# Top-k attention: both norms from one statistic on GpSimd, inner scale and bias in the film weights, 32-row score products, the choice at the end of VectorE's step

## What was changed

GpSimd adds two constants to one variance and takes both reciprocal roots at once, then writes the first norm's values and, from the same input, the inner norm's. VectorE no longer writes the first norm, and GpSimd negates the maxima. ScalarE copies the first norm's values where it scaled them. The inner norm's gain and bias go into the film weights once, ahead of the steps. ScalarE lays the keys down in one copy in place of four masked ones, and the scores are eight products of 32 rows in place of two of 128. Sums and reciprocals of a tile come after the first round of the next. The film product, its copy and the modulation of a tile come one step later than before.

```diff
+    def rstd(e, t, s):
+        two, rs = k.veps[:, 0, 2 * s:2 * s + 2], k.rstd[:, 0, 2 * s:2 * s + 2]
...
+        nc.gpsimd.tensor_tensor(two, k.mv[:, 0, s, 1:2].to_broadcast([P, 2]), k.eps2[:], ALU.add).then_inc(ln_ve_done.sem, 1)
...
+        nc.gpsimd.tensor_tensor(rs, two, k.half[:, 0:2], ALU.pow).then_inc(ln_rstd_done.sem, 1)
+    def norm(e, t, s):
...
+        nc.gpsimd.tensor_scalar(k.xn[:, s, 0, :], k.x[:, t, :], k.mv[:, 0, s, 0:1], k.rstd[:, 0, 2 * s:2 * s + 1],
+                                ALU.subtract, ALU.mult).then_inc(ln_out_done.sem, 1)
+        nc.gpsimd.tensor_scalar(XS[:, t, :], k.x[:, t, :], k.mv[:, 0, s, 0:1], k.rstd[:, 0, 2 * s + 1:2 * s + 2],
+                                ALU.subtract, ALU.mult).then_inc(b_out.sem, 1)
-    def keep_u(e, t, s):
...
-    def rstd_u(e, t, s):
...
-    def norm_in(e, t):
...
+    def negate_max(e, t, s):
+        e.wait_ge(tk.sem, tk.at(16 * t + 2))
         e.nop(nofuse=True)
+        nc.gpsimd.tensor_scalar(nm[:, s, :], m8[:, 0, :, 0], -SCALE, None, ALU.mult).then_inc(nm_done.sem, 1)
     def pool_step(e, t, s):
         o = 1 - s
+        negate_max(e, t, s)
         if more(t, 1):
             mask_scores(e, t + 1, o)
-        if more(t, 2):
-            keep_u(e, t + 2, s)
-        if more(t, 2):
-            norm_in(e, t + 2)
+        if more(t, 3):
+            norm(e, t + 3, o)
         if more(t, 2):
             e.wait_ge(v_full.sem, v_full.at(t + 1))
             e.nop(nofuse=True)
             ctx_copy(t + 2, s)
-        if more(t, 4):
-            rstd(e, ln_sems, t + 4, s, 0)
-            e.wait_ge(b_out.sem, b_out.at(t + 3))
-            rstd_u(e, t + 4, s)
-        if not (isinstance(t, int) and t == 0):
-            modulate(e, t - 1, o)
         if isinstance(t, int) and t < route.PAIRS:
             route.pool_pair(e, t)
+        if not (isinstance(t, int) and t < 2):
+            modulate(e, t - 2, s)
+        if more(t, 4):
+            rstd(e, t + 4, s)
...
+        V.scalar_tensor_tensor(wf[:, 0:D], wf[:, 0:D], once, gain, ALU.mult, ALU.mult)
...
     def topk_round(e, t, s, r):
...
-        if r == 0:
-            V.tensor_scalar(nm[:, s, :], m8[:, 0, :, 0], -SCALE, None, ALU.mult).then_inc(nm_done.sem, 1)
     def dve_step(e, t, s):
...
         topk_round(e, t, s, 0)
+        if not (isinstance(t, int) and t == 0):
+            head_sums(e, t - 1, o)
...
         topk_round(e, t, s, 1)
-        if more(t, 3):
...
-            norm_a(e, t + 3, o)
...
+    def head_sums(e, t, s):
+        V = nc.vector
         e.wait_ge(sel_done.sem, sel_done.at(t + 1))
+        e.nop(nofuse=True)
         V.tensor_reduce(sums[:, s, :], EX[:, s, :, :], AX.X, ALU.add).then_inc(n_step.sem, 1)
...
     def act_keys(e, t, s):
         e.wait_ge(k_full.sem, k_full.at(t + 1))
-        for h in range(H):
-            last = nc.scalar.activation(kbd[:, s, :, h, :], ps[:, 2, 0:P].rearrange("p (b j) -> p b j", b=2), ACT.Copy,
-                                        scale=head_of[:, h:h + 1])
-        last.then_inc(k_laid.sem, 1)
+        nc.scalar.copy(kT[:, s, :], ps[:, 2, 0:P]).then_inc(k_laid.sem, 1)
...
     def act_step(e, t, s):
...
-        if film:
-            act_scale(e, t - 1, o)
+        if not (isinstance(t, int) and t < 2):
+            act_film(e, t - 2, s)
         if more(t, 2):
             e.wait_ge(xt_full.sem, xt_full.at(t + 3))
             nc.scalar.copy(k.xnT[:, s, 0:P], ps[:, 0, 0:P]).then_inc(xt_laid.sem, 1)
             act_keys(e, t + 2, s)
-        if film:
-            e.wait_ge(a_full.sem, a_full.at(t))
-            nc.scalar.copy(aT[0:CTX, o, :], ps[0:CTX, 5, 0:P]).then_inc(a_laid.sem, 1)
+        if chosen:
+            act_scale(e, t - 1, o)
+        if more(t, 2):
+            act_query(e, t + 2, s)
         e.wait_ge(nm_done.sem, nm_done.at(t + 1))
         for h in range(H):
             last = nc.scalar.activation(EX[:, s, h, :], W[:, s, h, :], ACT.Exp, bias=nm[:, s, h:h + 1], scale=SCALE)
         last.then_inc(e_done.sem, 1)
-        if film:
-            e.wait_ge(c_full.sem, c_full.at(t))
-            nc.scalar.copy(cT[:, o, :], ps[:, 6, 0:P]).then_inc(cT_laid.sem, 1)
-        if more(t, 2):
-            act_query(e, t + 2, s)
+        if chosen:
+            act_turned(e, t - 1, o)
         if more(t, 3):
-            act_norm_u(e, t + 3, o)
-        if film:
-            act_film(e, t - 1, o)
+            act_keep_u(e, t + 3, o)
+        if chosen:
+            act_context(e, t - 1, o)
...
     def pe_scores(e, t, s):
...
         for b in range(2):
-            last = T.matmul(ps[64 * b:64 * b + 64, 3, 0:H * CTX], qT[:, s, 64 * b:64 * b + 64], flat(kbd[:, s, b, :, :]), start=True, stop=True)
+            toks = slice(64 * b, 64 * b + 64)
+            for h in range(H):
+                rows = slice(DH * h, DH * h + DH)
+                last = T.matmul(ps[toks, h, SC:SC + CTX], qT[rows, s, toks], kT[rows, s, toks], start=True, stop=True)
         last.then_inc(s_full.sem, 1)
...
     def pe_step(e, t, s):
...
         last.then_inc(v_full.sem, 1)
+        if not (isinstance(t, int) and t < 2):
+            pe_film_bias(e, t - 2)
+            pe_film(e, t - 2, s)
         if more(t, 2):
             pe_turn(e, t + 2, s)
             pe_keys(e, t + 2, s)
-        if film:
-            pe_film_bias(e, t - 1)
+        if more(t, 2):
+            pe_query(e, t + 2, s)
+        if chosen:
             pe_attn(e, t - 1, o)
             pe_context(e, t - 1, o)
-        if more(t, 2):
-            pe_query(e, t + 2, s)
-        if film:
-            pe_film(e, t - 1, o)
```

More of the change, by code:

```diff
@@ L132, in allocate @@
     k.eps = k.sb("eps", [P, GT])
+    k.eps2 = k.sb("eps_of_two_norms", [P, 2])
     k.xn = k.sb("xn", [P, 2, GT, D])
@@ L210, in pool @@
         e.wait_ge(zero.sem, zero.at(6))
+        nc.gpsimd.memset(k.eps2[:, 0:1], EPS).then_inc(zero.sem, 1)
+        nc.gpsimd.memset(k.eps2[:, 1:2], EPS * EPS / (1.0 + EPS)).then_inc(zero.sem, 1)
+        e.wait_ge(zero.sem, zero.at(8))
     def turn(n, bank):
@@ L1427, in attention_ssm @@
     mg = cv.f32(1)
-    head_of = cv.f32(H)
     first_row = k.ssm.t2[:].rearrange("p a c n -> p (a c n)")[:, 0:P]
@@ L1437, in attention_ssm @@
     qT = cv.f32(2, P)
-    kbd = cv.f32(2, 2, H, CTX)
+    kT = cv.f32(2, P)
     W = cv.f32(2, H, CTX)
@@ L1452, in attention_ssm @@
     hid_bank, out_bank = (1, 2, 4), (3, 7)
-    w_in, w2_in, prep = sem("w_loaded", None), sem("masks_loaded", None), sem("prepared", 7)
+    w_in, w2_in, prep = sem("w_loaded", None), sem("masks_loaded", None), sem("prepared", 9)
     prep_p, prep_t, prep_tt = sem("prepared_pool", 1), sem("text_mask_turned", 1), sem("text_mask_laid", 1)
     ln_sems = [sem("ln_" + n) for n in ("stats", "mv", "veps", "rstd", "out")]
-    ln_stats_done, ln_mv_done, _, ln_rstd_done, ln_out_done = ln_sems
-    b_step, b_rstd, b_out = sem("ln2_step", 3 * TILES), sem("ln2_rstd"), sem("ln2_out")
+    ln_stats_done, ln_mv_done, ln_ve_done, ln_rstd_done, ln_out_done = ln_sems
+    b_out = sem("ln2_out")
     u_kept, c_laid = sem("u_kept"), sem("ctx_tile")
@@ L1520, in ctx_copy @@
         nc.gpsimd.tensor_copy(cg[:, s, :], k.ctxT[:, bass.ts(t, P)]).then_inc(c_laid.sem, 1)
[L1522 to L1526, removed]
+    def rstd(e, t, s):
+        two, rs = k.veps[:, 0, 2 * s:2 * s + 2], k.rstd[:, 0, 2 * s:2 * s + 2]
+        e.wait_ge(ln_mv_done.sem, ln_mv_done.at(t + 1))
+        nc.gpsimd.tensor_tensor(two, k.mv[:, 0, s, 1:2].to_broadcast([P, 2]), k.eps2[:], ALU.add).then_inc(ln_ve_done.sem, 1)
+        e.wait_ge(ln_ve_done.sem, ln_ve_done.at(t + 1))
+        nc.gpsimd.tensor_tensor(rs, two, k.half[:, 0:2], ALU.pow).then_inc(ln_rstd_done.sem, 1)
+    def norm(e, t, s):
+        e.wait_ge(ln_rstd_done.sem, ln_rstd_done.at(t + 1))
+        if not (isinstance(t, int) and t < 2):
+            e.wait_ge(xt_full.sem, xt_full.at(t - 1))
+            e.wait_ge(u_kept.sem, u_kept.at(t - 1))
+        e.nop(nofuse=True)
[3 more added lines that the diff above has]
+                                ALU.subtract, ALU.mult).then_inc(b_out.sem, 1)
     def modulate(e, t, s):
         e.wait_ge(f_laid.sem, f_laid.at(t + 1))
+        e.wait_ge(b_out.sem, b_out.at(t + 1))
         e.nop(nofuse=True)
@@ L1535, in modulate @@
         nc.gpsimd.tensor_tensor(XS[:, t, :], XS[:, t, :], F[:, s, D:2 * D], ALU.add).then_inc(xs_done.sem, 1)
-    def keep_u(e, t, s):
-        e.wait_ge(ln_out_done.sem, ln_out_done.at(t + 1))
+    def negate_max(e, t, s):
+        e.wait_ge(tk.sem, tk.at(16 * t + 2))
         e.nop(nofuse=True)
-        nc.gpsimd.tensor_copy(U[:, t, :], k.xn[:, s, 0, :]).then_inc(u_kept.sem, 1)
-    def rstd_u(e, t, s):
[L1544 to L1552, removed]
-    def norm_in(e, t):
[L1556 to L1563, removed]
+        nc.gpsimd.tensor_scalar(nm[:, s, :], m8[:, 0, :, 0], -SCALE, None, ALU.mult).then_inc(nm_done.sem, 1)
     def mask_scores(e, t, s):
@@ L1606, in pool @@
             ctx_copy(t, t)
[L1607 to L1617, removed]
```

(82 more changed lines are left out.)

## What the kernel has to compute

```python
x = x + tanh(g_xattn[1]) * L1_xattn(layernorm(x), ctx_768, ...)

def L1_xattn(x_text, x_vision, ...):                    # H, DH, K_TOP = 4, 32, 32
    Q = (x_text @ Wq).reshape(Bb, Tt, H, DH)
    K = (x_vision @ Wk).reshape(Bb, Gg, H, DH)
    scores = einsum('bthd,bghd->bhtg', Q, K) / sqrt(DH)
    topv, topi = top_k(scores, K_TOP)                   # 32 of 64
    probs = softmax(topv)
    attn = zeros_like(scores).at[bi, hi, ti, topi].set(probs)
    c_t = einsum('btg,bgd->btd', attn.mean(axis=1), x_vision @ Wv) * text_mask[..., None]
    x = layernorm(x_text, g_norm_in, b_norm_in)         # the second, inner norm
    scale_in, shift_in = split(c_t @ W_film_in + b_film_in, 2)
    x = x * (1.0 + mod_gate * scale_in) + mod_gate * shift_in
    y = s4d(x, ...)                                     # a state space convolution over the tokens
    ...
```

## Baseline

| what | value |
|---|---|
| median of 3 runs | 1467.49 us (1460.1 to 1468.6) |
| span of the profiled execution | 1472.1 us, mean granted clock 0.958 |
| first and last replacement of the choice (its stage) | 477.8 and 718.5 us |
| 598 to 628 us: busy VectorE, TensorE, ScalarE, GpSimd | 28.86, 24.05, 23.65, 20.92 of 30 us |
| 658 to 688 us: the same | 28.77, 24.82, 23.32, 20.72 of 30 us |

### Profiler output for the unedited kernel

The page is one execution under the profiler, slowest core; times in us unless marked ns, Lnnn a source line. Parts: engine busy times, 40 slices in busy tenths (PEclk is TensorE's granted clock), DMA queues, the critical chain, the costliest instruction groups (busy, mean ns, idle before and its releaser), DMA issues.

```text
span 1472.1 us, 49263 instructions
## 1 busy us (share of the span) xinstructions
PE 1315.6 (89%) x17517; PEld 1012.5 (69%) x17517; DVE 1092.2 (74%) x4511; ACT 906.6 (62%) x1997; POOL 708.8 (48%) x1359
## 2 busy tenths in 40 slices
PE   6999999999757777788878799989999999999997
PEld 5788888888646444444546667667777777788885
DVE  6878878887432999999989743348889998866664
ACT  5666666565424776777413355455788888855553
POOL 3655555576444888776457421114434333333330
PEclk9999999999867998999989899999999999999999
DMA  8050000000444000800030010000000000000000
GB/s 193 3 129 0 0 0 1 3 28 14 123 136 119 15 15 17 187 1 1 2 69 1 1 38 0 0 1 2 3 2 0 0 3 3 2 10 7 7 15 23
DMA packets 67152, 43.15 MB, mean 29 GB/s; under 512 B 24746, under 2 KB 63492, under 8 KB 66884
## 3 DMA queue, kind: packets, MB, share of 16 engines
q1 hardware_dynamic: 58628, 33.97, 9.4%
q0 software_dynamic: 2048, 4.20, 1.0%
q10 hardware_dynamic: 6336, 3.15, 0.7%
HBM read 28.71 MB, written 12.58 MB: 28 GB/s over the span
## 4 chain that ended last, share of the span: by engine, by line
PE 60%; DVE 20%; ACT 8%; issue 7%; POOL 2%; DMA 1%; another core or an unknown queue 1%; DVEq 0%; SPq 0%; ACTq 0%; POOLq 0%
DVE arena L1711 5%; PE ps L2698 4%; PE ps L2350 4%; PE ps L337 4%; PE ps L344 4%; DVE arena L1705 4%; PE ps L386 4%; PE ps L2341 4%; PE ps L2705 4%; PE ps L366 4%; PE ps L2779 3%; PE ps L377 3%; PE ps L357 2%; PE ps L2759 2%; PE ps L2692 2%
## 5 line engine op out<-in xcount | busy, mean ns | idle before, releaser
L3211 POOL TENSOR_TENSOR arena<-arena 128x512 f32<-128x512 f32 x64 | 67.9, 1060 | 109.3 <-DVE arena L3133 109.3
L1711 DVE MATCH_REPLACE8 arena<-arena 128x64 f32<-128x64 f32 x512 | 101.7, 208 | 0.5 <-issue 0.2
L2203 DVE TENSOR_SCALAR_CACHE_REDUCE thr_hits<-thr_abs,thr_candidate 128x512 bf16<-128x512 f32 (+1 forms) x248 | 101.7, 476 | 0.0
L2350 PEld LDWEIGHTS ps<-arena,toeplitz 128*128 128x128 f32 x512 | 63.4, 192 | 21.8 <-issue 12.2
L1705 DVE MAX8 arena<-arena 128x8 f32<-128x64 f32 x512 | 75.8, 210 | 2.9 <-issue 2.0
L2423 ACT ACTIVATE toeplitz<-ps,arena 128x512 f32<-128x512 f32 x64 | 42.3, 685 | 57.8 <-PE ps L2341 57.7
L616 POOL TENSOR_TENSOR arena<-arena 128x1024 f32<-128x1024 f32 x32 | 61.4, 1919 | 33.8 <-DVE arena L557 33.8
L538 DVE TENSOR_REDUCE arena<-ps 128x16 f32<-128x1024 f32 x32 | 39.1, 1223 | 51.3 <-PE ps L357 51.3
L2698 PE MATMUL ps<-arena,toeplitz 96*128 96x128 f32 x512 | 70.5, 281 | 7.4 <-ACT arena L2932 5.1
L3185 POOL TENSOR_TENSOR ln_veps<-ln_mv,eps 128x1 f32<-128x1 f32 x64 | 12.3, 192 | 128.6 <-DVE ln_mv L2971 128.5
L386 PEld LDWEIGHTS ps<-arena 128*64 128x64 f32 x1024 | 60.3, 139 | 19.7 <-issue 11.3
(11 more groups left out here) (472 smaller groups left out, 4223.6 us busy)
## 6 DMA issues: line engine op xcount, KB each, us to landing
toeplitz<-ssm_toeplitz_scratch SPq DMA_DIRECT2D x2, 2048.0 KB, 18.1
arena<-L_ffn_packed SPq DMA_DIRECT2D x24, 128.5 KB, 3.1
toeplitz<-L_ffn_packed SPq DMA_DIRECT2D x24, 128.5 KB, 2.1
f_rows<-arena SPq DMA_DIRECT2D x2, 1536.0 KB, 9.5
f_outs<-arena ACTq DMA_DIRECT2D x12, 256.0 KB, 2.3
ssm_toeplitz_scratch<-ssm_padded_kernel SPq DMA_DIRECT2D x1, 2048.0 KB, 11.3
out<-x_res SPq DMA_DIRECT2D x8, 256.0 KB, 2.3
arena<-ctx SPq DMA_DIRECT2D x2, 768.0 KB, 5.9
```

The lines of the kernel that those rows point to most:

```text
L1711: ins = V.match_replace(W2[:, s, h, :], m8[:, r, h, :], src[:, s, h, :], TAKEN)
L2203: ins = V.tensor_scalar(self.hits[:, j, at:at + n], self.abs[:, at:at + n], self.cand[:, c:c + 1].bitcast(F32), 0.0, ALU.is_ge, ALU.add, a ...
L2350: last = nc.tensor.matmul(ps[:, 3 + x % 2, j * P:(j + 1) * P], hT[:, u % 3, j * P:(j + 1) * P], w2[:, x, c, :], start=(c == 0 and j == 0), ...
L3211: G_.tensor_tensor(probs, probs, rc[:, s, :].unsqueeze(2).to_broadcast([P, heads, CTX]), ALU.mult).then_inc(s_prob.sem, 1)
```

## Forecast, written ahead of the run

ScalarE and TensorE were to take over as bound at 7.5 us a step, about where VectorE was; some 5 us from gathers and a late loss of 0.4 us on 17 steps roughly cancel: 1467 us, between 1444 and 1488.

## Timing with the edit

New time over old: 1.0138, so slower.

The changed kernel takes 1488.22 us (median of 5 runs, 1481.79 to 1510.89) where the kernel before takes 1467.49 us: a ratio of 1.0138, with a 95% interval of 1.0102 to 1.0175. It is 1.4% slower. The profiled execution after is the longest of the five, with a mean granted clock of 0.928 against 0.947 to 0.953 in the others, so its rows show more time at the low clock than the median run has.

The account below looks back on a forecast made before the run.

Parts of the forecast that it names:

- VectorE would gain 0.55 us a step: In the changed stage, dropping norm values and negated maximum takes VectorE from about 7.1 to 6.6 us a step.
- a longer ring would take over, of 7.5 us: In the stage's steps, TensorE and ScalarE work waiting on each other sums to 7.5 us and becomes the bound.
- a late loss of 0.4 us on 17 steps: In the stage's late steps, a loss of 0.4 us each, roughly cancelled by some 5 us from earlier gathers.
- The gathers: In early steps, gathers start sooner in GpSimd's step; four waits of about 2.4 us may shrink, for some 5 us.
- The rival that I named: In the stage, TensorE overlaps score products and film, VectorE bounds at 6.6 us, gathers hidden: 1443 us; over 1% faster: 0.34.

Follow-up runs that it names:

- all four variants: The changed kernel with film bias moved (1441.14 us), an unused film bias product added (1461.01 us), film order undone (1455.18 us), or 128-row score products restored (1543.17 us).

## Afterwards

### Why the prediction was wrong

The prediction was no change, 1467 us. The kernel takes 1488.2 us, just above the stated range, which ended at 1488; it is 1.4% over before, with an interval that leaves out no change.

**Main cause.** The change puts the film bias and the film of a tile between the values and the transpose, on TensorE, ahead of ScalarE's whole step. That closes a ring of TensorE and ScalarE work, of 7.3 to 7.7 us at the full clock and 10.2 us when TensorE's products run at the low one, and it paces the steps in place of VectorE. With the film bias alone moved out of the ring, into TensorE's wait ahead of the mean attention, and all else kept, the kernel takes 1441 us: 47 us less than the changed kernel, and 1.5% less than the kernel before. (Each taken against the kernel before beside it, 1467.5 and 1463.1 us, it is 43 us.) Of these 47 us, 27 are the clock: with the bias left in the ring and one unused product of the same size in that wait, the kernel takes 1461 us, and its mean granted clock is 0.960 to 0.970 over whole runs, against 0.928 to 0.953 in the changed kernel.

**Step by step.**

- That VectorE would gain 0.55 us a step held. With the bias moved, the stage shrinks from 240.7 to 218.9 us, 0.70 us on each of 31 intervals; 3.8 us of that is VectorE's idle time for gathers, which leaves 0.58 us. Its late steps are then 6.4 to 6.8 us apart, where 6.6 was forecast.
- That a longer ring would take over, of 7.5 us, held in size at full clock, 7.32 and 7.7 us in the trace, in part by luck. The sum counted the exponentials, 1.07 us on ScalarE, and not the mean attention; in the step of 7.32 us the chain goes through the mean attention, 1.09 us on TensorE, and the exponentials run beside it.
- The step that failed is the sum that gave the ring one length, 7.5 us, with TensorE's products taken at full-clock durations from the kernel before, and the loss that followed from it, "a late loss of 0.4 us on 17 steps", 7 us in all. TensorE's part of the ring (context, scores, values, film bias and film) takes 3.42 us at the full clock and 6.28 us at the low one, and the step 7.32 and 10.18 us. In the kernel before these products lay beside VectorE's work: from 632 to 636 us the granted clock was 0.54, and VectorE's selections still came 6.86 and 7.75 us apart, as their neighbours did at 7.08 and 7.85 us. In the ring a low-clock step costs 2.86 us, and the low clock in all 27 us. I read the durations and not the clock that they hung on. At the full clock, with the unused product, 1461 us, the kernel is within 0.3% of the kernel before, as forecast.
- The gathers were mis-sized. I put 5 us on four waits that the chain showed as 2.4 us of DMA each; VectorE's idle time ahead of the additions in this stage was only 3.8 us before. It is 0.0 after, but that gave nothing where the ring was the limit.
- What I did not see: the stage begins at 467.4 in place of 477.9 us, and at 464 to 467 us in all four variants. The gain is there before the stage begins: the last product of the experts ahead of it starts at 464.5 in place of 474.7 us. Which part of the change brings it was not tried, and some of it may belong to the one profiled execution of the kernel before, whose span of 1472 us is longer than its median.
- The rival that I named was that small products overlap so well that VectorE stays the limit, at 1443 us. VectorE is the limit again once the bias leaves the ring, at 1441 us, but by that move and not by such an overlap; the nearness of the two times is no proof of it.

The Trainium skill, TensorE: Matmul & The Clock Gate, section Part 1, says that "the default state is throttled, and activity releases the throttle". By that rule waits in a ring would bring down the clock of the engine that waits, and the ring would then get longer. The traces agree: the stage's mean granted clock was 0.75 in the profiled execution of the changed kernel, and 0.97 with one more product in the wait. Within a step the fall comes at the end of TensorE's waits, so that the low level, 0.50, stands while the five products run.

Two other explanations fall. The 32-row score products do not bring the clock down: with them in place and the bias moved, the stage's mean clock is 0.95, and with products of 128 rows put back in the changed kernel it is 0.79 and the kernel takes 1543 us; the four masked key copies that come with them make 10% of the chain of its stage. And GpSimd's larger share of the norms does not hold VectorE: with the bias moved, the chain of a late stretch has only VectorE in it.

### What to carry to other kernels

When a product moves on an in-order engine, look at what now waits behind it, not only at its busy time: follow one buffer around both engines until it comes back, and add up that ring. Price TensorE's part of such a ring at both levels of its clock (here 3.42 and 6.28 us), since the ring can lower the clock that sets its own length. A product whose input is ready early belongs in a wait of TensorE and not between two products of the ring; here moving one such product was worth 43 to 47 us of 1488.

### What the hardware showed that was not expected

- More work made the kernel faster. A 512-column product that nothing reads, put into a wait in each step, raised the mean granted clock from 0.928 to 0.953 over whole runs to 0.960 to 0.970, and took 24 to 27 us off.
- The two levels show in one instruction: the film bias, two instructions of 512 columns, takes 1.02 to 1.13 us at 2.4 GHz and 2.0 to 2.1 us at 1.2 GHz. In its profiled execution the changed kernel goes through both levels in each of 17 steps in a row, some 170 us: the granted clock is 0.50 during five products and 1.00 in the waits behind them, though TensorE never stood still for more than about 1 us at a time in the steps read.
- Sixteen score instructions of 32 rows take 0.37 us at full clock, less than the 0.65 us of four value instructions of 128 rows beside them, with 1024 columns in all against 512. The Trainium skill, TensorEngine Tiling (Array Packing), section Key Properties, has it that different tiles of the array can load weights and multiply in parallel; these rows agree.
- GpSimd takes 0.79 to 0.81 us for one norm of 128x128 values, where VectorE took 0.36 us; with both norms and all else of its step it still waited 56.3 us for VectorE's first maxima in the changed kernel's stage.
